# The order of 16-bit and 32-bit passes in the joint step of a tower block with attention and experts

## The diff under test

In the joint steps the product with the batch matrix is issued after the key sums and the queries instead of ahead of the key sums, and the queries are issued ahead of the turning of the normalised tile instead of behind it. The steps from 128 on keep their order.

```diff
                     keys(s - 5)
                 if 0 <= u < ALL:
                     product_1(u)
+                if s >= ALL and 0 <= u < ALL:
                     product_2(u)
                 if s >= ALL and u - 6 < ALL:
                     turn_2(u - 6)
@@ -747,9 +748,13 @@
                     add_kx(s - 6)
                 if s >= ALL and s % 4 == 3 and 0 <= u - 11 < ALL:
                     ranks((u - 11) // 4)
+                if s < ALL and s % 4 == 0 and 0 <= u + 4 < ALL:
+                    queries((u + 4) // 4)
+                if s < ALL and 0 <= u < ALL:
+                    product_2(u)
                 if 0 <= s - 4 < ALL:
                     turn(s - 4)
-                if s % 4 == 0 and 0 <= u + 4 < ALL:
+                if s >= ALL and s % 4 == 0 and 0 <= u + 4 < ALL:
                     queries((u + 4) // 4)
```

## The computation

```python
h = tok(x)                                   # 16-point real DFT of patches, then @ W.T: (4, 4096, 256)
def attn(x):                                 # x = layernorm(h)
    q, k, v = split(x @ W_qkv + b_qkv);  q -= mean(q);  k -= mean(k)
    q2, k2 = q*q, k*k
    k2 = l2_normalize(k2 / (sum(k2) + 1e-7), axis=tokens)
    q2 = l2_normalize(q2 / (sum(q2) + 1e-7), axis=channels)
    kv = einsum('bnc,bnd->bcd', k2, v)       # one 256x256 matrix per batch
    return (v + q2 @ kv / sqrt(N)) @ W_out + b_out
h = h + attn(layernorm(h))
h = h + moe(layernorm(h))                    # 8 experts, top 2, 256 -> 256 gelu -> 256
```

## Where the time went without the edit

| what | value |
|---|---|
| median of 3 runs | 1698.3 us (1697.84 to 1701.49) |
| profiled execution, its own time | 1697.82 us |
| its span | 1696.0 us |
| PE busy | 1516.5 us (89%) |
| DVE busy | 1192.5 us (70%) |
| ACT busy | 1101.2 us (65%) |
| POOL busy | 730.3 us (43%) |

### Its profile

How to read it: one execution, slowest core, us unless ns; L and a number is a source line. 1 busy time by engine, 2 the same in 40 slices (tenths; PEclk the granted TensorE clock), 3 DMA queues, 4 the chain that set the end, 5 groups by cost and what they waited for, 6 DMA issues and landing times. The chain is left out here.

```text
span 1696.0 us, 45485 instructions
## 1 busy us (share of the span) xinstructions
PE 1516.5 (89%) x13769; PEld 1347.2 (79%) x13769; DVE 1192.5 (70%) x4041; ACT 1101.2 (65%) x2699; POOL 730.3 (43%) x672
## 2 busy tenths in 40 slices
PE   7899989999989999999998858834899999999984
PEld 6798878989889898988987646623789998877874
DVE  5455556778778788868787687773988887655552
ACT  1477756778767787867877455634788885544442
POOL 0011111124324343333333343562566576888887
PEclk9999999999999999999999768867999999999998
DMA  3323322233323333323332252235455556888886
GB/s 105 109 86 91 92 74 77 81 101 120 111 89 120 107 119 115 108 93 115 106 96 73 92 163 86 91 116 170 136 160 165 164 163 149 145 140 141 146 139 87
DMA packets 143209, 196.81 MB, mean 116 GB/s; under 512 B 19393, under 2 KB 111937, under 8 KB 142849
## 3 DMA queue, kind: packets, MB, share of 16 engines
q1 hardware_dynamic: 103424, 122.58, 25.4%
q0 software_dynamic: 39552, 71.34, 18.5%
HBM read 100.97 MB, written 92.87 MB: 114 GB/s over the span
## 5 line engine op out<-in xcount | busy, mean ns | idle before, releaser
L1547 POOL DMA_INDIRECT out<-y_all,row_at x284 | 374.0, 1317 | 164.0 <-DVE y_all L1415 72.7
L1534 POOL DMA_INDIRECT xs_rows<-xrow,slot_u x256 | 255.4, 998 | 284.9 <-DVE slot_u L1294 207.2
L280 PE MATMUL bank<-w_tok,x_hi 128*128 128x256 f32 x1024 | 306.0, 299 | 33.0 <-DVE m_at L1223 10.1
L281 PE MATMUL bank<-w_tok,x_lo 128*128 128x256 f32 x1024 | 293.0, 286 | 0.0
L282 PE MATMUL bank<-w_tok,x_hi 128*128 128x256 f32 x1024 | 292.6, 286 | 0.0
L1528 POOL TENSOR_TENSOR k4acc<-k4acc,k 128x256 f32<-128x256 f32 x124 | 98.7, 796 | 429.6 <-ACT k L813 429.6
L280 PEld LDWEIGHTS bank<-w_tok,x_hi 128*128 128x128 f32 x1024 | 199.4, 195 | 40.2 <-issue 22.5
L915 ACT ACTIVATE g_all<-bank,col 128x256 f32<-128x256 f32 x284 | 119.0, 470 | 132.7 <-PE bank L282 132.7
L281 PEld LDWEIGHTS bank<-w_tok,x_lo 128*128 128x128 f32 x1024 | 199.6, 195 | 0.6
L282 PEld LDWEIGHTS bank<-w_tok,x_hi 128*128 128x128 f32 x1024 | 199.3, 195 | 0.0
L280 PE MATMUL bank<-xT_all,w 128*128 128x256 f16 x568 | 156.4, 275 | 15.0 <-issue 13.1
(11 more groups left out here) (232 smaller groups left out, 4746.5 us busy)
## 6 DMA issues: line engine op xcount, KB each, us to landing
xg_all<-xs_rows SPq DMA_DIRECT2D x142, 260.0 KB
x_raw<-x_in SPq DMA_DIRECT2D x128, 288.0 KB, 2.9
h_rows<-h_a SPq DMA_DIRECT2D x128, 128.0 KB, 1.7
h_b<-h_rows SPq DMA_DIRECT2D x128, 128.0 KB, 2.8
xs_rows<-xnT SPq DMA_DIRECT2D x18, 260.0 KB, 3.4
out<-y_all,row_at POOLq DMA_INDIRECT x284
xs_rows<-xrow,slot_u POOLq DMA_INDIRECT x256, 2.9
y_all<-w_in SPq DMA_DIRECT2D x8, 512.0 KB, 4.3
```

What stands on the lines that cost most here:

```text
L280: eng.matmul(o, hi, w_hi, start=first, stop=False, skip_group_check=free)
L281: eng.matmul(o, lo, w_hi, start=False, stop=False, skip_group_check=free)
L1534: pool.indirect_dma_start(xs_rows[x], bass.IndirectOffsetOnAxis(slot_u[:, t // 4 % 2, t % 4, x:x + 1], 0), xrow[:, t % RING, :].bitcast(F3 ...
L1547: pool.indirect_dma_start(out, bass.IndirectOffsetOnAxis(row_at[:, r, hh:hh + 1], 0), y[r][:, hh * D:hh * D + D], None, compute_op=ALU.add ...
```

## On the chip

Run time went up by 0.66%.

The kernel takes 1710.36 us (median of 4 runs, 1707.38 to 1712.89) against 1698.39 us before: 1.0066 times as long, with a 95% interval of 1.0045 to 1.0087. The profiled execution took 1707.38 us, its span is 1705.6 us against 1696.0.

The account below looks back on a forecast made before the run. TensorE was taken to bound the joint steps; stalls of 13 us, or half if margins vary, less 2 us saved, gave +4 to +11. The forecast was 1705 us, between 1696 and 1713, with chance 0.60 for slower by over 0.2%.

Parts of the forecast that it names:

- TensorE bounds the joint steps: Joint steps: TensorE is busy 99.80 of 100 us, so saved passes pay and whatever makes TensorE wait costs.
- A stall of about 0.6 us in the query step: Query step: key sums and queries move earlier than VectorE's k_lo and pos allow, about 0.6 us of new TensorE idle time.
- How often it returns: Some 22 query steps: the stall returns in each, 13 us if all look alike, half of that if margins vary.
- Far enough ahead in the other steps: Joint steps without queries: VectorE is far enough ahead, so no stall was expected there.
- Fewer changes between 16-bit and 32-bit passes save about 2 us: Joint steps: 110 pairs of changes saved at perhaps 0.03 us each, some 3 us at most and likelier 2.
- The strongest way to the other side: Most query steps have over 0.6 us more margin, only saved changes left, 1695 us; chance 0.19 for faster by over 0.2%.
- A rival that fell: Joint steps, named with the follow-up runs: the turning behind the queries starts ScalarE and VectorE late, the whole +12 us; no chance given.

## Looking back

### Why the prediction was right in its direction and half of its size

**Main cause.** The change makes TensorE wait for VectorE in the query steps, every fourth of the joint steps 40 to 127. With product 2 (the product with the batch matrix) moved behind them, the key sums come 0.7 us earlier, and VectorE, late from choosing experts in the step before, has not written the low part of the keys that they read (k_lo): 0.48 us lost; the queries then wait 0.15 us for VectorE's read of the ranks (pos). With product 2 moved alone the kernel took 1711.68 us against 1700.81, 1.0060 times as long; with the whole change but VectorE writing both results earlier it took 1700.72 us, 1.0001 times as long. VectorE's new order has no gain of its own that could hide a loss: on the kernel before it took 1705.0 us, 1.0028 times as long. So moving product 2 brings the loss and making VectorE's results earlier removes it, with TensorE's order the same. About 0.1 us of the 0.48 is GpSimd's, by an estimate from rows that no run tested: k_lo took 0.57 us while GpSimd added to the sum of the keys' fourth powers, and 0.47 in the steps where nothing overlapped it.

**TensorE bounds the joint steps.** Right: each 0.1 us that it waits stays in the sum. It was busy 99.80 us of 100 before and 98.73 after, and had fallen back by 11.1 us at the end of the joint steps.

**A stall of about 0.6 us in the query step, read from the leads in the old trace.** Right: the forecast had the key sums start 0.47 us and the queries 0.6 us late; 0.48 and 0.63 were measured. That the match is so close is in part luck, as two errors cancel. The forecast put 0.07 us from the end of VectorE's result to the start of the pass that waits, a figure that it read from no row, and 0.14 to 0.15 were measured; the old trace has 0.15 as well, where its queries waited for pos. Against that, VectorE was 0.07 us less late than reckoned: k_lo ended 0.44 us behind the start of product 1's last pass, where the forecast took the 0.51 us of the old trace.

**How often it returns.** This term was undersized. The forecast named some 22 query steps, 13 us, and then took 4 to 11 us net as likely, because the margins might vary. The measured +12 us lie just outside that, and inside the stated range only because it is wider. The margins don't vary: the stall stood in all 17 query steps after the first choice of experts that don't hold the wait for a batch matrix, 0.61 us in each, so 10.4 us. Steps before that choice had none. The old trace had it already: in each of these 17 steps k_lo was ready 0.30 to 0.32 us ahead of the key sums, and the forecast had read one of them.

**Far enough ahead in the other steps.** This step failed. In the steps with the sums of norms the old trace has k_lo ready only some 0.6 us ahead of the key sums, less than the 0.7 us of the move, and TensorE lost 0.28 us there. k_lo is late there because it takes 0.93 us for 0.47 (medians): it begins while GpSimd's addition runs and ends 0.28 to 0.29 us behind it. Of that loss 0.2 us came back, as the embedding behind the norms no longer waits for the low part of its patches, so 0.07 us stay in each such step, about 1 us in all.

**Fewer changes between 16-bit and 32-bit passes save about 2 us.** This step failed. The saving is nothing that can be measured. Steps without queries and norms are as long as before, with a pair of changes fewer: where nothing is shifted in the record their means are 6.836 and 6.835 us. With the queries alone moved ahead of the turning, a pair fewer in each query step, the kernel took 1699.31 us against 1700.81, a ratio of 0.9999 (0.9986 to 1.0013). The 0.015 us per change came from starts printed to 0.01 us and from an assumed pitch of 0.107 us for 16 bits. The 16-bit passes of 256 and 257 columns show 0.11. With it, two pitches make 0.23 us where 0.24 was read, and what is left of the supposed cost is within the rounding. The Trainium skill, "TensorE: Matmul & The Clock Gate", section "Back-to-back issue gap", gives for isolated matmuls the columns over 2.4 GHz plus 2.5 ns, and so as an estimate 109 ns for 256 columns at the full clock; the trace agrees, with 0.11 us.

**The strongest way to the other side, wider margins in most steps and 1695 us.** It didn't come: neither the margins nor the saving were there.

**A rival that fell.** With the turning of the normalised tile behind the queries, ScalarE and VectorE start on it 2.6 us later. With the queries alone moved ahead of the turning, which makes it that late, the ratio was 0.9999.

Why the short read of the ranks comes so late: VectorE took it in the order of the program. The Trainium skill says so, "TensorE: Matmul & The Clock Gate", section "Architectural detail: the array is 16× 32×32, not 1× 128×128": VectorE and ScalarE take their instructions strictly in order. The trace agrees: pos ended 0.82 us behind k_lo after xn_lo and the statistics of h, and with the two written earlier in the program it ended 0.14 us behind k_lo.

### What to carry to other kernels

Before a consumer is moved earlier on the busiest engine, subtract the move from the time between the producer's end and the consumer's start, in every kind of step of the pattern and not only where the producer comes latest. What fell short of the 0.14 to 0.15 us that lie here between a producer's recorded end and the start of its consumer was lost in every such step, without a discount. Grouping passes of one width brought nothing here, so a gain from it has to be seen in the starts first. A list of waits counts only idle time outside the modelled records; where records overlap, the pitch of the starts gives the loss, here twice what the list said.

### What the runs showed of the hardware

- A change from 16-bit passes to 32-bit F32R passes or back has no price that these traces show. The first 32-bit pass is recorded early, by about 0.1 us behind passes of 256 columns (700.40 for 700.48) and 0.2 us behind passes of 512 (711.84 for 712.03), and long (0.36 to 0.47 us for 0.28). That looks like a cost when durations are summed: in the kernel before, the third of product 2's passes that holds the first one has a mean of 341 ns, the other two thirds have 294 and 295.
- From the recorded end of k_lo or pos to the first pass of TensorE that waited for it lie 0.14 to 0.15 us (708.48 to 708.63, 709.30 to 709.44, and 999.31 to 999.46 in the kernel before).
- F32R passes of 256 columns follow each other every 0.12 us, 16-bit ones every 0.11 us, both at a granted clock of 1.00.
- k_lo, one operation of VectorE on 128x256 elements, took from 0.45 to 0.94 us in the kernel after, and the long ones are those that met an addition of GpSimd on 128x256 elements. Where GpSimd's addition had begun first, k_lo ended 0.28 to 0.29 us behind its end (39 of 128). Where k_lo had begun first, it took its 0.47 us and the addition took longer: 1.02 us for 0.72 with k_lo written early (702.75 in that trace). By the records each of the two slows the other; no run took one of them away.
